# Criss-cross attention on one core: the residual add in 1 MB pieces, head parts in steps, feed slots renumbered

**Profile.** How to read it: one execution, slowest core, us unless ns; L and a number is a source line. 1 busy time by engine, 2 the same in 40 slices (tenths; PEclk the granted TensorE clock), 3 DMA queues, 4 the chain that set the end, 5 groups by cost and what they waited for, 6 DMA issues and landing times.

```text
span 3687.9 us, 72461 instructions
## 1 busy us (share of the span) xinstructions
PE 2946.6 (80%) x25884; PEld 1948.8 (53%) x25884; DVE 2067.1 (56%) x3144; ACT 1275.9 (35%) x3168; POOL 1885.8 (51%) x1876
## 2 busy tenths in 40 slices
PE   0799997876899995866699997767779999673666
PEld 0344446776444445766544444656744444573555
DVE  8666668623666667523366668732345555852222
ACT  0233336632233335622233333633313333460222
POOL 0699981000599983100189996210049999314444
PEclk9999997998999996989799998788989999686788
DMA  9789970699899997899899998799978887789999
GB/s 378 277 304 320 306 260 28 244 394 402 313 324 340 329 296 145 237 350 396 338 310 339 329 335 225 158 287 378 385 269 261 247 258 224 159 198 307 371 383 369
DMA packets 560298, 1085.44 MB, mean 294 GB/s; under 512 B 31648, under 2 KB 294816, under 8 KB 559520
## 3 DMA queue, kind: packets, MB, share of 16 engines
q1 hardware_dynamic: 162864, 579.92, 42.0%
q10 hardware_dynamic: 369648, 402.97, 30.7%
q0 software_dynamic: 27648, 100.68, 15.4%
HBM read 678.71 MB, written 505.41 MB: 321 GB/s over the span
## 4 chain that ended last, share of the span: by engine, by line
PE 61%; DMA 18%; issue 6%; DVE 6%; POOL 3%; ACT 2%; SPq 0%; ACTq 0%; POOLq 0%; DVEq 0%
PE banks L550 56%; DMA region_w<-v_rows_scratch 7%; DMA feed_tiles<-v_rows_scratch 5%; DMA out_dram<-region_c 3%; DVE region_b L1024 2%; PE banks L575 2%; DMA region_w<-v_scratch 1%; POOL out_dram L480 1%; DMA feed_tiles<-x_dram 1%; DVE region_c L1042 1%; POOL region_c L523 1%; DVE region_a L1106 1%; ACT region_c L826 1%; ACT region_a L824 1%; PE banks L637 1%
## 5 line engine op out<-in xcount | busy, mean ns | idle before, releaser
L550 PE MATMUL banks<-region_w,region_b 128*128 128x512 f16 x6144 | 1404.4, 379 | 0.0
L550 PEld LDWEIGHTS banks<-region_w,region_b 128*128 128x128 f16 x6144 | 595.6, 98 | 710.5 <-issue 29.8
L1123 DVE SCALAR_TENSOR_TENSOR region_c<-banks,region_c 128x512 f32<-128x512 f32 x512 | 344.8, 691 | 780.1 <-PE banks L550 311.8
L550 PE MATMUL banks<-region_b,region_w 128*128 128x128 f16 (+1 forms) x3840 | 528.7, 300 | 117.1 <-DMA region_w<-v_scratch 58.9
L466 POOL TENSOR_SCALAR region_b<-region_b,vectors 128x512 f16<-128x512 f32 x240 | 182.4, 772 | 857.2 <-DMA region_b<-x_dram 706.5
L774 ACT ACTIVATE region_b<-banks 128x512 f16<-128x512 f32 x512 | 304.2, 599 | 813.4 <-PE banks L550 721.9
L994 DVE SCALAR_TENSOR_TENSOR region_b<-banks,region_b 128x512 f16<-128x512 f32 x512 | 352.5, 689 | 406.3 <-ACT region_b L774 402.0
L480 POOL DMA_DIRECT2D out_dram<-x_dram x192 | 169.1, 984 | 608.9 <-issue 536.5
L550 PEld LDWEIGHTS banks<-region_b,region_w 128*128 128x128 f16 x3840 | 310.8, 106 | 309.1 <-issue 113.1
L550 PE MATMUL banks<-region_a,feed_tiles 128*128 128x128 f16 x3936 | 282.9, 238 | 231.9 <-DMA feed_tiles<-v_rows_scratch 181.8
L550 PEld LDWEIGHTS banks<-region_a,feed_tiles 128*128 128x128 f16 x3936 | 259.6, 108 | 251.2 <-DMA feed_tiles<-v_rows_scratch 152.5
(11 more groups left out here) (123 smaller groups left out, 4128.0 us busy)
## 6 DMA issues: line engine op xcount, KB each, us to landing
region_b<-x_dram SPq DMA_DIRECT2D x156, 1024.0 KB, 8.5
v_rows_scratch<-region_b ACTq DMA_DIRECT2D x128, 1024.0 KB, 7.2
v_scratch<-region_b ACTq DMA_DIRECT2D x128, 1024.0 KB, 9.7
out_dram<-region_c ACTq DMA_DIRECT2D x256, 512.0 KB, 9.4
out_dram<-x_dram POOLq DMA_DIRECT2D x192, 512.0 KB, 8.6
feed_tiles<-v_rows_scratch SPq DMA_DIRECT2D x164, 512.0 KB, 8.8
feed_tiles<-v_scratch SPq DMA_DIRECT2D x160, 512.0 KB, 7.1
feed_tiles<-x_dram SPq DMA_DIRECT2D x64, 1024.0 KB, 8.7
```

The costliest lines, as they stand in the source:

```text
L550: last = pe.matmul(dst, left[a](k), right[c](k), start=(at == 0), stop=(at == len(passes) - 1))
L1123: nc.vector.scalar_tensor_tensor(out=part, in0=bank4[:, s].rearrange("p (r n) -> p r n", r=R), scalar=ATT_DOWN, in1=part, op0=ALU.mult, op ...
```

**Timings so far.**

| what | value |
|---|---|
| median time (3 runs) | 3680.32 us (3680.14 to 3689.33) |
| profiled execution's own time | 3689.48 us |
| its span | 3687.9 us |
| TensorE busy | 2946.6 us, 80% |
| VectorE, ScalarE, GpSimd busy | 2067.1, 1275.9, 1885.8 us |
| moved by DMA | 1085.44 MB, mean 294 GB/s |
| residual issues | 192 of 512 KB, 8.6 us to landing |
| the chain that ended last | TensorE 61%, DMA 18%, issue 6%, VectorE 6%, GpSimd 3% |

**Computes.**

```python
y = group_norm(x, groups=32)
q, k, v = Wq @ y + bq, Wk @ y + bk, Wv @ y + bv    # per pixel; 64, 64 and 512 channels
e_row = einsum('bchw,bchi->bihw', q, k)            # a pixel against its row
e_col = einsum('bchw,bcjw->bjhw', q, k)            # and against its column, itself excluded
attn  = softmax(concat([e_row, e_col], 1), 1)
out   = einsum('bihw,bchi->bchw', attn[:, :w], v) + einsum('bjhw,bcjw->bchw', attn[:, w:], v)
return x + out
```

**Change tried.**

- A residual piece is 2,048 pixels of 128 channels (1 MB) instead of 1,024 (512 KB), 8 per channel chunk instead of 16.
- During the projection chunks 0 and 1 are added (before: chunk 0). During the turn four pieces of chunk 2 go out (before: chunk 1). The rest of chunk 2 and one piece of chunk 3 follow the turn; the last seven pieces wait until the column shifts have been loaded back from DRAM.
- The head parts were one block of nine VectorE instructions in the last chunk's middle step; they are twelve, one in each step from the middle on.
- Feed number `at` of a chunk goes to slot `(at + 4) % 6` instead of `at % 6`, so that slots 0 and 1 are last used by feeds 26 and 27 of 32 instead of 30 and 31.

```diff
+        def feed_slot(at):
+            return (at + IN_W + 2) % FEED
+        def slot_uses(b, t):
+            return [at for at in range(len(feeds(b))) if feed_slot(at) == t]
         def feed_uses(b, t):
-            return len(range(t, len(feeds(b)), FEED))
+            return len(slot_uses(b, t))
...
-        PIECE = H * W // UNITS
+        PIECE = 2048
+        PIECES = H * W // PIECE
...
-                        t = at % FEED
+                        t = feed_slot(at)
...
-                def pair(j, q):
+                def pair(j, q, k):
                     for s in range(NS):
                         group(j, q, s)
                     if b > 0:
-                        residual(0, j * 2 + q)
+                        residual(k, j * 2 + q - k * PIECES)
...
-                pair(0, 1)
-                with pool.Fori(1, NI // 2) as j:
-                    for q in range(2):
-                        pair(j, q)
+                pair(0, 1, 0)
+                for k in range(2):
+                    with pool.Fori(max(k * NI // 4, 1), (k + 1) * NI // 4) as j:
+                        for q in range(2):
+                            pair(j, q, k)
...
-                    if b > 0:
-                        residual(1, n)
+                    if b > 0 and n % 4 == 3:
+                        residual(2, n // 4)
                 if b > 0:
-                    for k in range(2, KC):
-                        for f in range(UNITS):
-                            residual(k, f)
+                    for f in range(UNITS // 4, PIECES):
+                        residual(2, f)
+                    residual(3, 0)
+                    pool.wait_ge(stack_in[1], (b + 1) * 3 * 16)
+                    for f in range(1, PIECES):
+                        residual(3, f)
...
-            def head_parts(b):
...
+            def head_high(b, k):
+                if k == 0:
+                    dve.wait_ge(x_head, 16 * b + 16)
+                    dve.wait_ge(v_done, b * NG * R + R)
+                    stand(dve, "dve")
+                nc.vector.tensor_scalar(x_high[0][:, k], x_pair[0][:, k, 0:PIX], ...).then_inc(first_parts, 1)
+            def head_wide(b, k):
+                wide = x_pair[0][:, k, 0:PIX]
+                dve.wait_ge(first_parts, 2 * b * KC + k + 1)
+                nc.vector.tensor_scalar(wide, wide, ...).then_inc(first_parts, 1)
+            def head_low(b, k):
+                dve.wait_ge(first_parts, (2 * b + 1) * KC + k + 1)
+                last = nc.vector.tensor_tensor(x_low[0][:, k], x_pair[0][:, k, 0:PIX], x_high[0][:, k], ALU.subtract)
+                if k == KC - 1:
+                    last.then_inc(parts_ready[0], 1)
+            HEAD = [(part, k) for part in (head_high, head_wide, head_low) for k in range(KC)]
...
-                        if turn and u == NG // 2:
-                            head_parts(b + 1)
+                        if turn and u >= NG // 2 and u - NG // 2 < len(HEAD):
+                            part, k = HEAD[u - NG // 2]
+                            part(b + 1, k)
```

**Outcome.** The kernel now needs 1.6% less time.

| kernel | median us (runs) | ratio to before | 95% interval |
|---|---|---|---|
| before | 3682.61 (4) | 1 | |
| after | 3622.44 (4) | 0.9841 | 0.9814 to 0.9869 |

The change takes about 60 us off; 102 were forecast, and the time lies inside the range. The profiled execution of after took 3635.74 us, its span is 3634.2.

A forecast was written before the change was run, and what follows sets the result against it. The projection was taken to run at TensorE's pace, DMA share already 0.97, with residual pieces delaying the attention. 3680 - 80 (residual) - 34 (image ends) + 12 (projection) = 3578 us, range 3500 to 3645.

The forecast's parts named there:

- The residual's tail: Attention of images 1 to 3: residual reaching into it falls from 7 to 3 MB, 27 of 46.5 us back each, 80 us.
- the 8 MB in the projection: Projection of images 1 to 3: 16 MB of residual instead of 8, charged 12 us in all.
- the image's end: End of an image: weights' wait goes whole, 25 us, and a third of the head block's wait, 9 us; 34 us.
- The way to the other side: Projection: no DMA room left, 8 MB cost about 53 us in each of three images, ending near 3725 us; slower 0.07.
- The weights' wait: TensorE at an image's end: 8.23 and 8.46 us waits vanish as slots 0 and 1 free four feeds earlier, 25 us.
- the wait behind VectorE's block of head parts: TensorE, 8.53 us in image 1: about a third goes, since the feeds then bind, 9 us.

**Why the prediction came out on the right side and was too large.**

The main cause of the 60 us: no residual reaches into the attention any more and the column shifts no longer queue behind it, 139 us together in images 1 to 3; and 80 of them are paid back in the projections of images 1 and 2, where the DMA engines had no room for 8 MB more. Two things behind the projection carry the gain, and each was taken away. Without GpSimd's wait for the shifts, the kernel took 3686 us, ratio 1.0000 to before (0.9981 to 1.0019). The size of the pieces was varied with 8 MB in the projection: the time is 3632 us with 1 MB pieces behind it, but 3695 us with those pieces halved.

That the time lies inside the range is in part luck. The residual's tail gave 139 us instead of 80, the 8 MB in the projection cost 83 instead of 12, and the image's end gave nothing instead of 34: errors of 59 us one way and 105 the other.

**The residual's tail was to fall from 7 to 3 MB and give 80 us.** The mechanism and the price per MB were right: the tail fell to nothing, the three attentions are 117 us shorter and the way from join to attention 21.5 us, together 46 us per image, all of the 46.5 that image 1 had paid over image 0. The attentions of images 1 and 2 now take 259.6 us, as image 0's 261.0. The step that failed is the point from which the 12 MB behind the turn were counted. The prediction let all of them start at the join, at 8.3 us per MB. But the turn now issues 4 MB instead of 8, and 5 of the 12 MB were out before the join began. Only 7 MB were left behind GpSimd's wait for the shifts, and they took 53.6 us in image 1 from the first issue to the last landing, 7.7 us per MB; by an estimate at 8.3 they would have run some 4 us into the attention.

The pace itself hangs on the size of the pieces. GpSimd issues at most three and, in most cases, goes on when the last of them has landed, so a larger piece puts more bytes in flight: with 8 MB in the projection, pieces of 1 MB went out at 6.8 us per MB and halves at 9.4.

**The 8 MB more in the projection were charged 12 us.** This term was mis-sized most: the projections grew by 51, 49 and 10 us. 10, 8.6 and 8.5 of these are another wait (below), and the rest, 41 and 40 us in images 1 and 2, is the DMA load. The way to the other side that the prediction named, DMA engines with no room left, came true in images 1 and 2, at a price of 40 instead of 53 us per image, and not in image 3, which gathers no statistics (DMA share 0.79 before, 0.87 now). Room can be told from the profile before: 8 MB of residual take 47 us of the 16 engines' time, at 5.9 us per MB; at a share of 0.97 image 1's projection had 13 us of it idle, at 0.79 image 3's had 90. That estimate gives 34 us and nothing. That it is the bytes, and not how they stand, is shown: the same 16 MB in 512 KB pieces spread over both groups of a pair left the projections at 482 and 480 us; 8 MB instead of 16 brought them to 442 and 442.

**So placing 8 MB in the projection was worth nothing.** With them taken out again the projections gave 77 us and the attentions took 78, and the time, 3632 us, does not differ from after's 3622 within the intervals (both are 0.9841 of the kernel before). They cost about 39 us in each of two projections or 26 us in each of three attentions; the DMA share is 0.96 to 0.97 in the one stage and 0.98 to 1.01 in the other. Only image 3's projection took them for nothing.

**The image's end was to give 34 us, and gave none.** The weights' wait did go, 25 us in all. The next wait stood right behind it: ScalarE and VectorE begin an image when the last output store of the image ahead has landed, 13.5 us after the last attention matmul of image 0. TensorE now starts without waiting for the weights, and stops 9.99, 8.55 and 8.53 us inside the first group. With the old feed slots put back alone the weights' wait returned (7.5 us), the stop went, and the time stayed at 3624 us. The prediction took the releaser that the wait was put down to for the only one. The other 9 us were to come from the wait behind VectorE's block of head parts. That wait did shrink, in image 1 from 8.53 us in one piece to 2.9 us in eight. That it shortened the attention is not shown: image 0's attention, which has nothing of the residual in it, took 258.5 us before and 257.1 to 261.5 us in the seven kernels with the head parts in steps, and no run put the block back alone.

**The turn, in which q and k are rearranged between the projection and the column scores, was not in the sum.** Before, GpSimd's copies of k were held up by waits of 4 to 8 us at its residual issues. In after no copy is held up in this way, and another wait came: VectorE's first copy of the turn takes 13.85 us while GpSimd's copies and issues run without a break. With no issues in the turn, the way from the projection's end to the join is 63.1 us instead of 71.3; but then the pieces that follow stand in front of the shifts' store, and join to attention grows by 6 to 8 us. The time, 3627 us, did not change.

What stays open: how much of the DMA engines' time in the projection goes back to the small packets (V is stored there in runs of 512 bytes and 2 KB); no run changed that. That GpSimd's stream of instructions holds something that VectorE's copy needs is read from the timelines and from the run without issues in the turn; no run changed that sharing itself.

**What to carry to other kernels.**

A transfer off the critical path is not free of cost where DMA engines are the limit: before moving bytes into another stage, set the engines' time that they take (5.9 us per MB here) against what is idle in that stage (0.03 of 430 us here). Where a small transfer is on the path (96 KB of shifts), keep bulk transfers from being issued ahead of it: a wait in the issuing engine was worth 60 us here. When a wait is to go, look for the next one that ends within a few microseconds of it; here the weights hid the output store.

**What the runs showed of the hardware that was not expected.**

A store of 96 KB took 1.8 us to land with no bulk transfer ahead of it, 9.29 us with two residual pieces of 1 MB issued 5 to 6 us earlier, and 15.12 us with three, issued 3 to 4 us earlier. In the last two cases it landed some 0.2 us after the last of these pieces. The Trainium skill, "DMA: Bandwidth & Descriptors", section "Queues, rings and completion order", says that each DMA engine goes round the queues by whole packets, so that one queue's packet is drained ahead of the next queue's; the three landings agree with this, though no run here varied the packets alone.

VectorE's SBUF copy (128 x 512, int32) took about 0.74 us alone, 1.5 us alternating with GpSimd's copies in image 0, and 13.85 us where GpSimd's copies followed DMA issues and ran without a break. The Trainium skill, "SBUF — State Buffer", section "SBUF: two separate sides", says that GpSimd and some kinds of VectorE instruction share a pair of ports under an exclusive lock, whose loser blocks for the other's whole instruction. The 1.5 us agree with it; the 13.85 us are longer than any one instruction of GpSimd's, none of which is recorded at over 2 us there, so, if it is this lock, the loser was passed over for a row of instructions.

TensorE's stops cost more than their length. In image 1's projection the seven stops of 24.9 us and the first of 10 went with a mean granted clock of 0.95 and 446 us of busy time, against 432 us at 0.98 where only the first stop was left. Behind the stop that ends at 1034.05 us the granted clock is 0.50, the lower level of 1.2 GHz, for over 5 us, with matmuls of 0.63 us instead of 0.38; from 1040.88 to 1090.60 us it is 1.00 again. Of the 51 us by which that projection grew, 35 are standstill and 16 are slower matmuls.
